# Choice of experts spread over slots, and all expert tiles written out

## The diff under test

`choose(a, b)` becomes `choose(a, b, i)`, which issues only operation i of the five. In the attention stage VectorE issues operation n % 8 of the batch of eight chunks before the current one, in the slots where n % 8 is under 5: batches 0 to 7, 8 to 15 and 16 to 23, over chunks 8 to 12, 16 to 20 and 24 to 28. Each operation still waits for the one before it, now at its own start. The last batch is issued after the stage as before. `FFN` takes the loop range (1, 1), so that the expert slots of TensorE, ScalarE and VectorE are straight code too; tile numbers in them become constants.

```diff
-FFN = (8, -1, (1, 4), 4)
-FFN_S = (8, -1, (1, 1), 4)
+FFN = (8, -1, (1, 1), 4)
...
-            slots(pool, *FFN_S, slot)
+            slots(pool, *FFN, slot)
...
-            def hop(ins):
+            def mark(ins):
                 hops[0] += 1
                 ins.then_inc(s_route, 1)
+
+            def hop(ins):
+                mark(ins)
                 dve.wait_ge(s_route, hops[0])
 
-            def choose(a, b):
-
-                dve.wait_ge(s_lgr, b)
...
+            def choose(a, b, i):
+
+                if i == 0:
+                    dve.wait_ge(s_lgr, b)
+                dve.wait_ge(s_route, hops[0])
+                wide = [P, b - a, NE]
+                if i == 0:
+                    return dve.tensor_reduce(top[:, a:b], logits[:, a:b], AX_X, ALU.max)
+                if i == 1:
+                    return dve.tensor_tensor(hot[:, a:b], logits[:, a:b],
+                                             top[:, a:b].unsqueeze(2).to_broadcast(wide), ALU.is_equal)
...
                 if it := att_item(k, u, LOGIT):
                     n, g, r = it
-                    if n in (16, 24):
-                        choose(n - 16 if n == 16 else 16, n)
+                    batch = n // 8 * 8
+                    if batch >= 8 and n % 8 < 5:
+                        mark(choose(batch - 8, batch, n % 8))
...
-            choose(24, NCH).then_inc(s_chosen, 1)
+            for i in range(4):
+                mark(choose(24, NCH, i))
+            choose(24, NCH, 4).then_inc(s_chosen, 1)
```

More of the change, by code:

```diff
@@ L787, in _ @@
             hops = [0]
-            def hop(ins):
+            def mark(ins):
                 hops[0] += 1
                 ins.then_inc(s_route, 1)
+            def hop(ins):
+                mark(ins)
                 dve.wait_ge(s_route, hops[0])
-            def choose(a, b):
-                dve.wait_ge(s_lgr, b)
[L797 to L805, removed]
+            def choose(a, b, i):
[8 more added lines that the diff above has]
+                                             top[:, a:b].unsqueeze(2).to_broadcast(wide), ALU.is_equal)
+                if i == 2:
+                    return dve.tensor_tensor(hot[:, a:b], hot[:, a:b],
+                                             con("weight8").unsqueeze(1).to_broadcast(wide), ALU.mult)
+                if i == 3:
+                    return dve.tensor_reduce(best[:, a:b], hot[:, a:b], AX_X, ALU.max)
+                return dve.tensor_tensor(chosen_ne[:, a:b], hot[:, a:b],
+                                         best[:, a:b].unsqueeze(2).to_broadcast(wide), ALU.is_equal)
             def slot(k, u):
```

## What the kernel has to compute

```python
logits = xf @ Wr.T + br
expert_idx = jnp.argmax(logits, axis=-1)
h = jax.nn.relu(jnp.einsum('td,efd->etf', xf, W1) + b1[:, None, :])   # D_FF = 1024
y = jnp.einsum('etf,edf->etd', h, W2) + b2[:, None, :]
out = y[expert_idx, jnp.arange(xf.shape[0])]
...
x = x + gb * out
```

## Baseline

| what | value |
|---|---|
| time, median of 3 | 511.64 us (509.81 to 511.87) |
| the profiled execution's own time | 508.18 us |
| its span | 506.4 us |
| TensorE busy | 464.9 us (92%) |
| VectorE busy | 392.4 us (77%) |
| ScalarE busy | 328.0 us (65%) |
| GpSimd busy | 285.5 us (56%) |
| mean granted clock of TensorE | 0.967 of full speed |

### Profiler output for the unedited kernel

The page is one execution under the profiler, slowest core; times in us unless marked ns, Lnnn a source line. Parts: engine busy times, 40 slices in busy tenths (PEclk is TensorE's granted clock), DMA queues, the critical chain, the costliest instruction groups (busy, mean ns, idle before and its releaser), DMA issues.

```text
span 506.4 us, 15060 instructions
## 1 busy us (share of the span) xinstructions
PE 464.9 (92%) x4399; PEld 405.4 (80%) x4400; DVE 392.4 (77%) x1030; ACT 328.0 (65%) x863; POOL 285.5 (56%) x463
## 2 busy tenths in 40 slices
PE   7989999999998999988578899999999999999992
PEld 3688988888886899977434899889888898899981
DVE  2689898888897889887494787777777877788861
ACT  2437677777776677765321877867777777777860
POOL 2337777777776577745627166555655645564332
PEclk8899999999998999998699999999999999999997
DMA  8764444433444443311005234334333343323210
GB/s 285 234 226 159 136 145 125 120 123 117 140 135 143 143 129 135 117 42 42 31 2 128 65 95 95 88 83 90 84 93 84 78 93 83 89 56 54 40 28 0
DMA packets 45192, 52.60 MB, mean 104 GB/s; under 512 B 25935, under 2 KB 38866, under 8 KB 42968
## 3 DMA queue, kind: packets, MB, share of 16 engines
q1 hardware_dynamic: 39192, 37.86, 25.4%
q0 software_dynamic: 4992, 12.60, 9.4%
q10 hardware_dynamic: 960, 1.57, 0.9%
HBM read 36.13 MB, written 13.51 MB: 98 GB/s over the span
## 4 chain that ended last, share of the span: by engine, by line
PE 36%; issue 27%; POOL 19%; DVE 9%; DMA 3%; POOLq 2%; ACT 2%; DVEq 1%; SPq 0%; ACTq 0%
PE ps_qk L1112 10%; POOL arena L497 6%; POOL out_rows L513 5%; POOL arena L509 5%; PE ps_o L1064 5%; PE ps_kv L1072 5%; PE ps_va L1118 4%; PE ps_o L1060 3%; PE ps_va L1100 3%; PE ps_h L1127 2%; DMA bqk_sb<-in_bqk 2%; PE ps_h L1079 2%; PE ps_k L1087 1%; PE ps_x L1136 1%; POOL arena L504 1%
## 5 line engine op out<-in xcount | busy, mean ns | idle before, releaser
L1195 PE MATMUL ps_o<-w,arena 128*128 x936 | 108.8, 273 | 6.8 <-issue 3.8
L1195 PEld LDWEIGHTS ps_o<-w,arena 128*128 128x128 f16 x936 | 88.2, 98 | 21.7 <-issue 10.8
L988 DVE COPY w<-w 128x2048 f16 x78 | 60.7, 779 | 33.5 <-PE ps_va L1183 22.0
L620 ACT ACTIVATE arena<-ps_qk,arena 128x128 f32<-128x128 f32 x156 | 44.6, 368 | 52.2 <-PE ps_qk L1183 51.2
L509 POOL TENSOR_TENSOR arena<-arena 128x256 f32<-128x256 f32 x39 | 28.1, 721 | 65.8 <-DVE arena L1021 65.8
L1112 PE MATMUL ps_qk<-arena,wqkv_sb 128*128 128x128 f32 x512 | 63.9, 279 | 1.3 <-DMA bqk_sb<-in_bqk 1.3
L1112 PEld LDWEIGHTS ps_qk<-arena,wqkv_sb 128*128 128x128 f32 x512 | 61.2, 196 | 2.2 <-DMA bqk_sb<-in_bqk 2.2
L513 POOL DMA_INDIRECT out_rows<-arena,slot_token x39 | 43.1, 1105 | 34.0 <-POOL arena L509 32.0
L1183 PE MATMUL ps_qk<-arena,w 128*128 128x128 f16 x936 | 58.6, 219 | 2.7 <-DMA arena<-arena 1.6
L1183 PE MATMUL ps_va<-arena,w 128*128 128x128 f16 x936 | 58.6, 219 | 0.3 <-ACT arena L620 0.3
L1183 PEld LDWEIGHTS ps_qk<-arena,w 128*128 128x128 f16 x936 | 55.2, 98 | 4.3 <-issue 3.4
(11 more groups left out here) (174 smaller groups left out, 911.6 us busy)
## 6 DMA issues: line engine op xcount, KB each, us to landing
w<-in_w_raw SPq DMA_DIRECT2D x16, 1024.0 KB, 5.2
token_rows<-arena SPq DMA_DIRECT2D x64, 128.0 KB, 1.9
arena<-in_x SPq DMA_DIRECT2D x32, 128.0 KB, 2.1
b_sb<-in_b2b SPq DMA_DIRECT2D x1, 1024.0 KB, 7.0
w<-in_wmod ACTq DMA_DIRECT2D x1, 768.0 KB, 9.3
wqkv_sb<-in_wqkv SPq DMA_DIRECT2D x1, 768.0 KB, 8.6
mod_rows_sb<-mod_rows SPq DMA_DIRECT2D x1, 768.0 KB, 4.9
arena<-token_rows,slot_token POOLq DMA_INDIRECT x39, 3.7
```

What stands on the lines that cost most here:

```text
L620: last = act.activation(hid[:, f, :], bank[("qk", "va")[h]][:, (f % 4) * P:(f % 4 + 1) * P], ACT.Relu, bias=consts_now[:, r, f:f + 1], sca ...
L988: dve.tensor_copy(now[:, :, i * F // 2:(i + 1) * F // 2], of[:, :, i * F // 2:(i + 1) * F // 2]).then_inc(s_w1, 1)
L1195: last = pe.matmul(bank["o"][:, 0:D], hid_parts[:, r % 2, b, f, :], w[:, bass.ds(m + 1, 1), a, f * D:(f + 1) * D].rearrange("p a d -> p (a ...
```

## Forecast, written ahead of the run

The prediction took TensorE to set the expert stage's pace. From 511.6 us it took 6.5 us for the expert stage and 2 us for attention, giving 503.1 us; it forecast 503 us, 499 to 508 us in 8 of 10 cases.

## Timing with the edit

The kernel now needs 2.3% less time.

| what | before | after |
|---|---|---|
| time, median | 511.05 us (507.91 to 513.69, 10 executions) | 498.74 us (496.51 to 502.23, 10 executions) |
| ratio of the two | | 0.9772, 95% interval 0.9738 to 0.9807 |
| the profiled execution's own time | 508.18 us | 499.37 us |
| its span | 506.4 us | 497.6 us |
| TensorE, VectorE, ScalarE, GpSimd busy | 92%, 77%, 65%, 56% | 93%, 79%, 66%, 58% |

The kernel is faster by 12.3 us in the medians. The two profiled executions differ by 8.8 us: the one of before lies near the fast end of its ten.

A forecast was written before the change was run, and what follows sets the result against it.

The forecast's parts named there:

- The expert stage's period: Expert stage: a tile takes 5.67 us in the loop, and written out each of 24 should fall to about 5.36 us.
- The ceiling of 7.4 us: Expert stage: the most that writing out the loop could gain, 24 periods x 0.31 us = 7.4 us.
- this term: Expert stage: gain counted as 6.5 us, since GpSimd gathers and scatters every tile in scarcely less than that period.
- What made a tile in the loop 0.31 us longer: Expert loop: 0.31 us per tile from register arithmetic, register waits and jumps on the queues of TensorE, VectorE and ScalarE.
- The choice of experts: Attention stage: spreading VectorE's operations over fifteen slots, most hidden behind TensorE, was counted as a gain of 2 us.
- a bound of 3.9 us: Second half of attention: TensorE's idle time ended by VectorE's logits, 3.9 us, bounds what spreading can return there.
- The way to the other side: Expert stage: fetching straight code stalls 24 tiles by 0.5 us each, losing 4.6 us; 516 us; slower by over 0.5%: 0.05.

## Afterwards

### Why the prediction was right on the direction and loose on the cause

The main cause of the measured gain is a load on TensorE's own queue. Ahead of each tile's product with W2, TensorE's queue loads the number of the tile's expert, at a point where 1.0 us of queued matmuls or less is left. In the loop that load took 0.53 us in the median, up to 0.81 us, and in about half of the tiles the matmuls ran out before the queue was through; written out it took 0.30 us in the median and mostly stayed hidden. With the code of TensorE alone written out the ratio of the times was 0.983, with that of VectorE and ScalarE alone 0.995, with all three 0.983. With all loops left and only the load moved ahead of the next tile's first product it was 0.982 (503.8 against 513.3 us): this run shows that the load at its old place was most of the loop's cost. How much of that was its length, and how much that the queue came to it late, is not separated. The rest of the gain comes from spreading the choice of experts: alone it had the ratio 0.995.

Point by point:

- **The time.** 503 us was forecast, 499 to 508 us as the range, from 511.6 us. The median came out at 498.74 us, a hair below the range; the ratio 0.977 applied to the 511.64 us known at the time gives 500.0 us, inside it. The gain was 11.7 to 12.3 us where 8.5 us were forecast.
- **The expert stage's period.** Comparing the tiles inside the loop (5.67 us) with the written-out tiles on either side (5.34 and 5.38 us) was the right reading: the new period is 5.43 us. The ceiling of 7.4 us was cut to 6.5 us because GpSimd was said to need scarcely less than a period for its gathers and scatters. By the timed runs this term was mis-sized: the straight code alone gained 1.7% of 510.2 us, 8.8 us (interval 7.2 to 10.5). The traces show less in the expert stage itself, 5.9 us in the profiled pair and 7.1 us with the straight code alone, and where the rest of the timed gain lies is not shown. The reason for the cut was wrong: in the changed kernel GpSimd stood 59.3 us over the 39 tiles, 1.5 us a tile, waiting for VectorE's result, and it had stood 65.8 us before. What kept a few tiles long was a late transpose by DMA (0.43 and 0.80 us of TensorE's idle time at two tiles), a late result of VectorE (0.32 us at one) and four long loads, up to 0.72 us.
- **What made a tile in the loop 0.31 us longer.** The prediction laid this on register arithmetic, waits against register values and jumps, on three queues. That step failed: it left out the load of the expert's number, and it counted engines that did not pace. Writing out the other two engines' loops gave the ratio 0.995 (interval 0.991 to 0.999), and with TensorE's loop, its jumps and its waits against registers all kept, moving the load gave the whole gain. The Trainium skill says in "Runtime: NRT & Kernel Launch", section Instruction fetch mechanics, that a taken branch to code outside the fetched window stalls the engine and that this is one reason to write code out. Here three branches per engine were removed. On TensorE's queue they took 0.21, 0.21 and 0.08 us, and the periods they fell in were 5.49, 5.77 and 5.44 us, beside 5.67 us on the average of the loop, so this trace gives that rule no visible share.
- **The choice of experts.** 2 us were forecast from a bound of 3.9 us of TensorE's idle time. In the traces attention became 3.6 us shorter with the whole change and 4.6 us with spreading alone, as much as that bound or a little more; but the five traces with the choice in its two old places differ by 1.5 us among themselves (217.2 to 218.7 us). The timed run of spreading alone gave 2.6 us (interval 0.7 to 4.5), so the 2 us stand. The mechanism held: TensorE's idle time ended by VectorE's logits fell from 3.9 to 0.6 us between 60 and 232 us. It is the spreading that does it: the same batches of eight run in one piece left three gaps of 1.6 us, and attention at 219.3 us against 218.0 us before.
- **The way to the other side.** Stalls from fetching more straight code were priced at 0.5 us per tile and were not seen. The instruction queues moved 0.2 MB more, and 16 of the 24 tiles that had been in the loop took 5.30 or 5.31 us, a little less than the mean of those written out before.

The profiled pair shows 8.8 us of the 12.3. The traces show by how much executions differ apart from the change: one step at the start takes 6.5 us, or 9.6 us in two traces where TensorE's granted clock was 0.66 there, and the way from the ranks to the first tile took from 32.6 to 36.0 us over the eight kernels. Which of these makes up the missing 3.5 us in the medians was not settled.

### What to carry to other kernels

If a loop is slower than the same slots written out, look first at what the pacing engine's own queue executes between two groups of matmuls, and when. In this kernel the register load was best issued where a long group of queued work still lay ahead of its use: that one move was worth as much as writing out 24 tiles on three engines. A chain of small dependent operations on an engine whose next result the pacing engine awaits is best issued one link per slot; cutting it into smaller blocks alone returned nothing in the one trace taken of it.

### What the runs showed of the hardware

TensorE's queue arrived at the load 1.0 us before the queued matmuls ended, or later: in the kernel before at 400.1 us with the last group ending at 401.1 us, and at 355.4 us with it ending at 356.0 us; in the changed kernel at 389.3 us with the next product starting at 390.26 us. "Perfetto Trace Analysis" of the Trainium skill, section Sequencer Loop, says that engine instructions are pushed into a queue while the sequencer executes control instructions itself. The trace agrees: the load ran while matmuls were still running, and only that part of it and of the steps behind it which went beyond the queued matmuls became idle time.

The same load of one number took from 0.30 to over 0.80 us at one and the same place in the code. With TensorE's loop it took 0.53 us in the median, in straight code 0.30 us with single loads up to 0.72 us in the changed kernel, and with the loop kept but the load moved ahead of the next tile's first product none of 24 took over 0.31 us. So neither the loop nor an address in a register is needed for a long load or enough for one, and no run here shows what lengthens it.
